# Two Mamba directions and a mixture of experts on one core: all tasks of a chunk in new slots, the B rows copied by ScalarE, masked expert weights on VectorE

## The chip, the cores and the metric

One core of one Trainium2 chip runs the whole program in one launch. The time is the device time of an execution in microseconds; the median of three runs is 4747.02 us (4744.63 to 4750.57). The core's engines are TensorE (PE), VectorE (DVE), ScalarE (ACT), GpSimd (POOL) and SyncE (SP), each with its own instruction queue, which it works off in order.

## The reference

The input x has 4 sequences of 2048 positions with 256 features. A forward and a backward Mamba block read it (the backward one in reversed order). Their outputs go through a common projection, x is added, and a layer norm follows. Then comes a layer with a shared expert and 8 routed experts, of which the two with the highest logits count at each position, and a second residual and layer norm. Shortened:

```python
xi, z = split(x @ in_W.T)                       # 512 channels each
xc = silu(causal_conv4(xi) + conv_b)
x_dbl = xc @ xproj_W.T                          # 16 columns for dt, 16 for B, 16 for C
dt = softplus(x_dbl[:, :16] @ dt_W.T + dt_b)
h[t] = exp(dt[t] * A) * h[t-1] + (dt[t] * xc[t]) * B[t]     # 512 channels x 16 states
y = sum_n(h * C) + xc * D
out = (y * silu(z)) @ out_W.T

x = layernorm(x + concat(out_fwd, flip(out_bwd)) @ proj_W.T + proj_b)

logits = x @ routing_W.T + expert_bias
combine = where(logit is one of the top 2, sqrt(softplus(logits)), 0)
routed = sum_e combine[e] * (silu(x @ rW1[e] + rb1[e]) @ rW2[e] + rb2[e])
x = layernorm(x + silu(x @ sW1 + sb1) @ sW2 + sb2 + routed)
```

Everything is float32.

## The kernel before

**Windows and steps.** A sequence is cut into 4 chunks of 512 positions; 4 sequences and 2 directions make 32 windows. A window is one chunk of one direction, and has 64 steps. A step is one `tensor_tensor_scan` on VectorE over 512 positions (L897): its 128 partitions hold 32 channels with 4 of the 16 states each. The scan needs dA = exp(dt*A), which ScalarE makes with one `Exp` (L622), and u = dt*x*B. Four steps are a group. In steps 0 and 1 of a group VectorE multiplies u itself (L878, `u_vec`, in PSUM) from B rows that lie in PSUM (`b_ps`); for steps 2 and 3 GpSimd makes both u in one instruction (`times_b`, L741, `u_pool`), and ScalarE puts dA into PSUM (`da_pool`). When the four scans of a group are done, GpSimd multiplies the four h by the C rows (`times_c`, L752, `p`), and TensorE sums p over the states into the bank `y` (`add_up`, L1093). So a window has 16 groups.

**The rings between the engines.** h has 8 buffers: the scans of group g may start when times_c of group g-2 is done. p has 2 groups of buffers: times_c of group g waits for add_up of group g-2. da_vec has 3 buffers and da_pool 2: the `Exp` of a step waits for the scan three (or two) steps of its kind earlier, so that ScalarE can be some 4 steps ahead of VectorE. u_vec is one buffer, b_ps two banks.

**What else runs in a window.** While the scans of one window run, the inputs of the next are made (`front`): x0 to x3 and z0 to z3 are the input projection's products in TensorE (L993), c0 to c3 the convolution as four products with diagonal weights (L984), xp, dt0 to dt3 the small projections, w0 to w3 copies of xc by TensorE for dt*x. All of them go through the one PSUM bank `fb`: ScalarE empties it (X, V, Z, XP, D, in capitals), for w VectorE (dx0 to dx3, L803), and the next task may only then begin. SX and SZ are one `Silu` each over 2048 columns (L524, L528), SP the `Softplus` (L532). For each change of the function's table ScalarE has an ACT_TABLE_LOAD. The last window's y is gated (`gate`, L811), multiplied by out_W (`project`, L1008) and staged (L562). From the second sequence on (24 of the 32 windows) each window also takes 256 positions of the finished sequence before it through the expert layer (`expert`): a1, a2 add the parts on GpSimd, n0 to n3 are the norms, tr a transpose, lg the logits, q1 to q7 the ranking of the 8 logits (VectorE, L842 to L856), up0 to up4 and h0 to h8 the hidden layers, sp, p1 (L722) and p2 (L726) the weights, ct and cb0 to cb3 their spreading over the partitions (L1047, L1055), m0 to m3 the product with the hidden values (L862), dn0 to dn4 the second product (L1071), s2 its addition (L866). After the last window a tail does 8 such units for the last sequence, four at a time, phase by phase (`TAIL`).

**What sets the order.** Tables written out by hand: `PE_SLOTS`, `ACT_SLOTS`, `DVE_SLOTS`, `POOL_SLOTS` for the next window's inputs, `MOE_PE`, `MOE_ACT`, `MOE_DVE`, `MOE_POOL` for the expert layer, `PROJ_PE` and `PROJ_ACT` for the projection. An entry (s, name) means: this engine issues the task right after its own instructions of step s. A slot is a place in one engine's queue, not a time. The functions `front`, `expert` and `project` carry the waits. SP issues every DMA in the order of its function `window`: B and C rows (`load_b`, `load_c`), dt and dt*x over all partitions (`load_spread`, two DMAs of 1 MB), the next inputs and weights (`load_front`), results.

## Time and profile before

| | us |
|---|---|
| median of 3 runs | 4747.02 |
| the profiled execution | 4752.86 |
| its span, first to last instruction | 4751.1 |
| until the first window starts on VectorE | 100.3 |
| first window | 137.9 |
| 7 further windows without expert work | 884.3 (126.3 each) |
| 23 windows with expert work | 3218.4 (139.9 each) |
| last window (no next inputs) | 126.5 |
| from its last scan to the end | 283.7 |

The boundaries are the starts of L903, VectorE's first instruction in a window; the last boundary is the last scan's end. In the profile a row of instructions has start and duration in us; a bracket behind it is the time for which the engine was idle before, and whose instruction ended that. Durations of neighbours overlap a little, since an engine's instructions are pipelined; where a spacing is meant it is the difference of two starts. A row of stretches has, behind its bounds: its length, the busy us (and instructions) of PE, PE's weight loads, DVE, ACT and POOL, PE's granted clock as a share of 2.4 GHz, the DMA engines' busy share, and GB/s. The chain of work that ended last is shared by PE with 38%, DVE with 20%, POOL with 19% and ACT with 10% of the span; no engine holds it for long.

### The profile page before, as it was taken

The page shows a single profiled execution, that of the slowest core. Times are in us where ns is not written, and L with a number is a line of the kernel's source. Part 1 is how long each engine was busy: PE and PEld are TensorE (multiplying, and loading weights), DVE is VectorE, ACT ScalarE, POOL GpSimd, SP SyncE. Part 2 cuts the span into 40 slices and gives each one's busy share as a digit, 9 for nine tenths or more (in the row PEclk, how much of TensorE's full clock was granted, in tenths as well). Part 3 has the DMA queues.
Part 4 walks back from the last instruction along what each step waited for, and adds up shares of the span by engine and source line. Part 5 has one row for each costly group of instructions (what it writes and reads, how often), then busy time and mean ns, then how long its engine had stood idle before and what let it go on. Part 6 is the DMA issues. An engine that isn't in the chain of part 4 may idle for free.

```text
span 4751.1 us, 42186 instructions
## 1 busy us (share of the span) xinstructions
PE 3928.7 (83%) x12818; PEld 1702.1 (36%) x12818; DVE 3683.2 (78%) x4072; ACT 2505.5 (53%) x4085; POOL 3809.4 (80%) x1677
## 2 busy tenths in 40 slices
PE   6788888877888888888888888888888888887787
PEld 2222222222333333333333333333333333333466
DVE  1788888888888888788888888888888888889611
ACT  2555555555555555555555555555555556554422
POOL 1788888888988888898888898888889888889721
PEclk8888888888898899898899989889998889998777
DMA  3233333234433332334343343333334334324300
GB/s 138 111 131 131 117 130 125 105 115 150 153 142 138 141 140 106 146 143 158 122 156 128 114 153 142 139 140 140 117 143 146 147 128 151 138 102 153 108 0 18
DMA packets 169433, 606.46 MB, mean 128 GB/s; under 512 B 16731, under 2 KB 66917, under 8 KB 121590
## 3 DMA queue, kind: packets, MB, share of 16 engines
q1 hardware_dynamic: 169206, 603.77, 34.7%
q8 instruction: 101, 1.65, 0.1%
q14 instruction: 126, 1.03, 0.1%
HBM read 508.81 MB, written 94.90 MB: 127 GB/s over the span
## 4 chain that ended last, share of the span: by engine, by line
PE 38%; DVE 20%; POOL 19%; issue 12%; ACT 10%; DMA 1%; DVEq 0%; SPq 0%; POOLq 0%; ACTq 0%
POOL p L752 10%; DVE h L897 10%; PE fb L984 6%; PE fb L993 6%; PE mb L1071 5%; POOL u_pool L741 5%; DVE u_vec L878 4%; PE y L1093 4%; PE mb L1008 3%; PE fb L977 3%; PE b_ps L1081 2%; ACT da_pool L622 2%; DVE small L856 1%; ACT xc L524 1%; DVE small L848 1%
## 5 line engine op out<-in xcount | busy, mean ns | idle before, releaser
L752 POOL TENSOR_TENSOR p<-h,c_rows 128x2048 f32<-128x2048 f32 x512 | 2315.3, 4522 | 569.8 <-DVE h L897 569.5
L897 DVE TENSOR_TENSOR_SCAN h<-da_vec,state,u_vec 128x512 f32<-128x512 f32 x1024 | 1310.5, 1280 | 417.5 <-ACT da_vec L622 305.7
L897 DVE TENSOR_TENSOR_SCAN h<-da_pool,state,u_pool 128x512 f32<-128x512 f32 x1024 | 1265.5, 1266 | 200.0 <-ACT da_pool L622 193.0
L741 POOL TENSOR_TENSOR u_pool<-spread,b_rows 128x1024 f32<-128x1024 f32 x512 | 1209.3, 2362 | 47.9 <-DMA spread<-dtx_d 47.9
L622 ACT ACTIVATE da_pool<-spread,a_neg 128x512 f32<-128x512 f32 x1024 | 698.9, 683 | 738.0 <-DVE h L897 737.2
L1081 PE MATMUL b_ps<-b_rows,ident 128*128 128x512 f32 x1024 | 635.7, 707 | 188.4 <-DVE u_vec L878 187.2
L622 ACT ACTIVATE da_vec<-spread,a_neg 128x512 f32<-128x512 f32 x1024 | 722.2, 717 | 86.7 <-DVE h L897 86.3
L1093 PE MATMUL y<-p,fold 128*32 128x512 f32 x4112 | 648.6, 709 | 138.0 <-POOL p L752 137.9
L878 DVE TENSOR_TENSOR u_vec<-b_ps,spread 128x512 f32<-128x512 f32 x1024 | 704.8, 688 | 17.0 <-PE b_ps L1081 1.8
L993 PE MATMUL fb<-x_t,fw 128*128 128x512 f32 x1024 | 516.8, 628 | 60.4 <-ACT zs L554 30.4
L984 PE MATMUL fb<-xi,fw 128*128 128x512 f32 x1024 | 471.1, 602 | 93.3 <-ACT xi L547 69.7
L1081 PEld LDWEIGHTS b_ps<-b_rows,ident 128*128 128x128 f32 x1024 | 195.0, 210 | 477.0 <-DVE u_vec L878 305.0
L984 PEld LDWEIGHTS fb<-xi,fw 128*128 128x128 f32 x1024 | 188.5, 191 | 346.8 <-issue 218.2
L993 PEld LDWEIGHTS fb<-x_t,fw 128*128 128x128 f32 x1024 | 186.6, 196 | 344.3 <-issue 234.1
L1093 PEld LDWEIGHTS y<-p,fold 128*32 128x32 f32 x4112 | 87.0, 116 | 608.0 <-issue 312.1
L1008 PE MATMUL mb<-out_w,zs 128*128 128x256 f32 x1056 | 261.6, 391 | 2.3 <-ACT stage L562 1.4
L1071 PE MATMUL mb<-wbuf,hid 128*128 128x256 f32 x864 | 243.7, 440 | 0.0
L1008 PEld LDWEIGHTS mb<-out_w,zs 128*128 128x128 f32 x1056 | 193.5, 191 | 89.7 <-issue 66.0
L1041 PE MATMUL mb<-large,wbuf 128*128 128x256 f32 x864 | 216.3, 391 | 6.5 <-DVE small L831 6.5
L973 PE MATMUL fb<-xc,ident 128*128 128x512 f32 x256 | 166.3, 735 | 65.1 <-DVE dt L803 64.4
L1055 PE MATMUL mb<-thin,ident 9*128 9x256 f32 x384 | 154.3, 537 | 69.0 <-DVE hid L862 69.0
L1071 PEld LDWEIGHTS mb<-wbuf,hid 128*128 128x128 f32 x864 | 185.7, 223 | 66.8 <-issue 37.7
(266 smaller groups left out, 3632.7 us busy)
## 6 DMA issues: line engine op xcount, KB each, us to landing
spread<-dt_d SPq DMA_DIRECT2D x128, 1024.0 KB, 6.2
spread<-dtx_d SPq DMA_DIRECT2D x128, 1024.0 KB, 8.3
fw<-in_fw SPq DMA_DIRECT2D x33, 2048.0 KB, 10.3
wbuf<-in_w SPq DMA_DIRECT2D x49, 1152.0 KB, 7.4
b_rows<-bc SPq DMA_DIRECT2D x32, 1024.0 KB, 5.0
dt_d<-dt SPq DMA_DIRECT2D x32, 1024.0 KB, 5.1
dtx_d<-dt SPq DMA_DIRECT2D x128, 256.0 KB, 2.0
c_rows<-bc SPq DMA_DIRECT2D x128, 256.0 KB, 3.7
```

The lines of the kernel that those rows point to most:

```text
L622: nc.scalar.activation(out, dt_s[:, i % 2, s % 4, :], ACT.Exp, scale=a_neg[:, win.d, s:s + 1]).then_inc(s_exp, 1)
L741: nc.gpsimd.tensor_tensor(u_pool[:, at:at + 2, :], dtx_s[:, i % 2, 2:4, :], b_rows[:, e, q:q + 1, :].broadcast_to([P, 2, T]), ALU.mult).th ...
L752: nc.gpsimd.tensor_tensor(p[:, to:to + 4, :], h[:, at:at + 4, :], c_rows[:, q:q + 1, :].broadcast_to([P, 4, T]), ALU.mult).then_inc(s_mul, 1)
L878: nc.vector.tensor_tensor(u_vec[:, :], b_ps[s // 4 % 2][:, :], dtx_s[:, i % 2, s % 4, :], ALU.mult).then_inc(s_u_vec, 1)
L897: nc.vector.tensor_tensor_scan(h[:, s % RING, :], da, u, state[:, win.d, s:s + 1], ALU.mult, ALU.add).then_inc(s_scan, 1)
L984: mm = nc.tensor.matmul(fb[:, :], conv_d[:, i, k, :], xi[:, i % 2, k:k + T], start=(k == 0), stop=(k == TAPS - 1))
L993: mm = nc.tensor.matmul(fb[:, :], in_w[:, k, col:col + P], x_t[:, k, :], start=(k == 0), stop=(k == 1))
L1008: mm = nc.tensor.matmul(mb[:, 0:DM], zs[:, pd, k, t * P:(t + 1) * P], out_w[:, pd, k, :], start=(k == 0 and pd == 1), stop=(k == NT - 1))
L1041: mm = nc.tensor.matmul(ex.mb[:, (e % 2) * UNIT:(e % 2 + 1) * UNIT], w1[:, k, e, :], ex.x1_t[:, k, :], start=(k == 0), stop=(k == 1))
L1071: mm = nc.tensor.matmul(out, ex.hid[:, e - 1, t * P:(t + 1) * P], w2[:, e - 1, :], start=False, stop=(e == EALL))
L1081: nc.tensor.matmul(b_ps[g % 2][:, :], ident[:, :], b_rows[:, e, g % 4, :], start=True, stop=True).then_inc(s_b_ps, 1)
L1093: mm = nc.tensor.matmul(y[SUB * c:SUB * (c + 1), :], fold[:, :], p[:, 4 * (g % P_GROUPS) + c, :], start=False, stop=(q == 3))
```

## The change

1. The B rows get into the `b_ps` banks by a ScalarE copy instead of a TensorE product with the identity: one copy after the `Exp` of step 1 of each group, 16 per window.
2. All tables are new. x0 and c0 of the next window's inputs are issued in slots 59 and 62 of the window before (`following`); each ScalarE slot is 5 to 7 steps behind the TensorE slot whose bank it empties, where it was 3 before; z1 to z3 are spread to slots 34 to 45. SZ leaves the slot of SH (46) and goes to 53. n2, n3 and the POOL tasks before them move into the next window.
3. The ranking on VectorE: q1 to q6 and q8 are `scalar_tensor_tensor`; the comparisons come per 128 positions (four of 64 columns), `is_equal` takes the place of `is_ge` and a subtraction, and q8 compares and multiplies in one instruction, in place of q7 on VectorE and p2 on GpSimd.
4. SP: the store of dt goes behind the third `load_spread`, `load_front` behind the `load_spread` of the next window, the result stores between the stage stores. In the tail sp comes after h6 and h7.

```diff
 PE_SLOTS = table(
-    (0, "x0"), (3, "c0"), (5, "x1"), (7, "c1"), ..., (17, "z0"), (18, "z1"),
-    (20, "xp"), (24, "dt0"), (25, "dt1"), (28, "dt2"), (29, "dt3"), (32, "z2"), (33, "z3"),
+    (-5, "x0"), (-2, "c0"), (1, "x1"), (3, "c1"), ..., (15, "c3"), (19, "z0"),
+    (22, "xp"), (26, "dt0"), (28, "dt1"), (30, "dt2"), (32, "dt3"), (34, "z1"), (37, "w0"), (40, "z2"), ...
 ACT_SLOTS = table(
-    (3, "X0"), (6, "V0"), (8, "X1"), ..., (18, "V3"), (19, "Z0"), (20, "Z1"), (20, "SX"), (24, "XP"), ...
+    (1, "X0"), (5, "V0"), (7, "X1"), ..., (22, "V3"), (22, "SX"), (25, "Z0"), (28, "XP"), ...
...
+            def b_to_psum(win, g, off):
+                if g == 0:
+                    act.wait_ge(s_b, win.at(s_b, 16, off - 1))
+                act.wait_ge(s_u_vec, win.at(s_u_vec, 2 * ((g - 2) % GROUPS) + 2, off if g >= 2 else off - 1))
+                e = win.d if off == 0 else win.nd
+                nc.scalar.copy(b_ps[g % 2][:, :], b_rows[:, e, g % 4, :]).then_inc(s_b_ps, 1)
...
+                    if s % 4 == 1:
+                        g = s // 4 + 1
+                        if g < GROUPS or not win.last:
+                            b_to_psum(win, g % GROUPS, g // GROUPS)
...
-                        if s // 4 + 1 < GROUPS or not win.last:
-                            b_to_psum(win, (s // 4 + 1) % GROUPS, (s // 4 + 1) // GROUPS)
...
+                    if after:
+                        for name in PE_SLOTS.get(s - STEPS, ()):
+                            front(after, name)
...
-                elif name == "p2":
-                    op = nc.gpsimd.tensor_tensor(ex.comb[:, :, 0:NEXP], ..., ex.chosen[:, :, :], ALU.mult)
...
+                        out, cmp = (ex.cmp_gt, ALU.is_gt) if k in "13" else (ex.cmp_eq, ALU.is_equal)
+                        op = stt(out[:, t, :, :], other, 1.0, own, ALU.mult, cmp)
...
+                        if name == "q5":
+                            op = stt(same, same, 1.0, before[:, :], ALU.mult, ALU.mult)
...
+                            dve.wait_ge(ex.m_pool, win.unit(ex.m_pool, MPOOL_AT["p1"]))
+                            op = stt(ex.comb[:, :, 0:NEXP], ex.rank[:, :, :], 1.5,
+                                     ex.root[:, :].rearrange("p (t e) -> p t e", t=2), ALU.is_lt, ALU.mult)
```

TensorE's queue before, across the end of one window with expert work and the start of the next. `mb` takes the experts' products, `fb` the next inputs (`xi` the convolution), `y` the sums:

```order
L1071 MATMUL mb<-wbuf,hid 128x256 x9
L1081 MATMUL b_ps<-b_rows,ident 128x512
L1093 MATMUL y<-p,fold 32x512 x4
L1081 MATMUL b_ps<-b_rows,ident 128x512
L1093 MATMUL y<-p,fold 32x512 x4
L993 MATMUL fb<-x_t,fw 128x512 x2
L984 MATMUL fb<-xi,fw 128x512 x4
L1081 MATMUL b_ps<-b_rows,ident 128x512
```

And in the changed kernel, from the end of the experts' product (L1097) on:

```order
L1097 MATMUL mb<-wbuf,hid 128x256 x8
L1019 MATMUL fb<-x_t,fw 128x512 x2
L1110 MATMUL y<-p,fold 32x512 x4
L1010 MATMUL fb<-xi,fw 128x512 x4
L1110 MATMUL y<-p,fold 32x512 x4
L1019 MATMUL fb<-x_t,fw 128x512 x2
L1010 MATMUL fb<-xi,fw 128x512 x4
L1110 MATMUL y<-p,fold 32x512 x4
```

The b_ps products are gone. x0 stands ahead of the sum of the old window's group 13, c0 ahead of that of group 14, and c1 ahead of that of group 15, which the gate at step 5 of the new window needs.

ScalarE's queue before, at steps 18 to 23 of the same kind of window (`xc` 128x512 is V3, `zs` are Z0 and Z1, `xc` 128x2048 is SX):

```order
L550 ACTIVATE xc<-fb,conv_b 128x512
L569 ACTIVATE state<-h,carry 128x4
L622 ACTIVATE da_pool<-spread,a_neg 128x512
L554 COPY zs<-fb 128x512
L622 ACTIVATE da_vec<-spread,a_neg 128x512
L554 COPY zs<-fb 128x512
L524 ACT_TABLE_LOAD
L524 ACTIVATE xc<-xc 128x2048
L585 COPY large<-mb 128x512
L622 ACT_TABLE_LOAD
L622 ACTIVATE da_vec<-spread,a_neg 128x512
```

And changed, steps 20 to 23 (`stage` is the third staging, `large` 128x256 are n0 and n1):

```order
L573 COPY stage<-mb 128x256
L599 ACTIVATE large<-large,small 128x256 x2
L641 ACTIVATE da_vec<-spread,a_neg 128x512
L589 COPY b_ps<-b_rows 128x512
L641 ACTIVATE da_pool<-spread,a_neg 128x512
L561 ACTIVATE xc<-fb,conv_b 128x512
L535 ACT_TABLE_LOAD
L535 ACTIVATE xc<-xc 128x2048
L580 ACTIVATE state<-h,carry 128x4
L641 ACT_TABLE_LOAD
L641 ACTIVATE da_pool<-spread,a_neg 128x512
```

The two zs copies no longer stand between V3 and SX, and a b_ps copy has come in.

VectorE's queue before, at steps 21 to 25, where the ranking stands (`small<-small` are its instructions, in this order q1 and q2, q3, q4):

```order
L811 TENSOR_TENSOR zs<-y,zs 128x512
L831 TENSOR_TENSOR small<-mb,router_b 128x16
L897 SCALAR_TENSOR_TENSOR h<-da_pool,state,u_pool 128x512
L842 TENSOR_TENSOR small<-small 128x128 x2
L897 SCALAR_TENSOR_TENSOR h<-da_pool,state,u_pool 128x512
L846 TENSOR_TENSOR small<-small 128x128
L878 TENSOR_TENSOR u_vec<-b_ps,spread 128x512
L897 SCALAR_TENSOR_TENSOR h<-da_vec,state,u_vec 128x512
L848 TENSOR_TENSOR small<-small,before 128x128
```

And changed, steps 22 to 26:

```order
L858 TENSOR_TENSOR small<-mb,router_b 128x16
L923 SCALAR_TENSOR_TENSOR h<-da_pool,state,u_pool 128x512
L870 SCALAR_TENSOR_TENSOR small<-small 128x64 x2
L904 TENSOR_TENSOR u_vec<-b_ps,spread 128x512
L923 SCALAR_TENSOR_TENSOR h<-da_vec,state,u_vec 128x512
L870 SCALAR_TENSOR_TENSOR small<-small 128x64 x2
L904 TENSOR_TENSOR u_vec<-b_ps,spread 128x512
L923 SCALAR_TENSOR_TENSOR h<-da_vec,state,u_vec 128x512
L874 SCALAR_TENSOR_TENSOR small<-small,before 128x128
```

The ranking starts a step later and in smaller pieces; its operands lie in SBUF as before. (The scan L897, in a profile TENSOR_TENSOR_SCAN, has the same name in these rows as the new instructions.)

## Rows read from the trace of the kernel before

**Rows 1.** Stretches: 7 windows without, 23 with experts, the last, the end.

```profile
238.20:1122.50 884.30, 707.09 (x2052) 231.22 (x2048) 732.60 (x743) 487.02 (x770) 774.11 (x281) 0.86 0.34 127
1122.50:4340.90 3218.40, 2730.78 (x9154) 1190.44 (x9150) 2661.91 (x2923) 1784.18 (x2920) 2739.69 (x1197) 0.91 0.38 138
4340.90:4467.40 126.50, 92.39 (x310) 40.53 (x310) 116.48 (x124) 58.97 (x104) 114.88 (x43) 0.77 0.33 115
4467.40:4751.10 283.70, 230.16 (x888) 181.27 (x888) 58.43 (x169) 77.83 (x145) 70.98 (x101) 0.78 0.07 24
```

**Rows 2.** Waits in 1122.5 to 4340.9: us in total, times, longest us.

```profile
POOL p L752 <- DVE h L897: 419.9, 148, 10.4
DVE h L897 <- ACT da_vec L622: 219.9, 70, 5.8
DVE h L897 <- ACT da_pool L622: 138.3, 92, 2.6
DVE large L866 <- PE mb L1071: 75.7, 23, 3.3
DVE small L831 <- PE mb L1027: 26.6, 23, 2.1
```

**Rows 3.** Timeline of GpSimd in the window 2661.5 to 2801.7.

```profile
2719.52 4.54 POOL L752 TENSOR_TENSOR p<-h,c_rows 128x2048 f32<-128x2048 f32 x1 [8.74 <-DVE h L897]
...
2755.00 4.53 POOL L752 TENSOR_TENSOR p<-h,c_rows 128x2048 f32<-128x2048 f32 x1
...
2761.81 4.53 POOL L752 TENSOR_TENSOR p<-h,c_rows 128x2048 f32<-128x2048 f32 x1
```

**Rows 4.** Timeline of ScalarE in that window.

```profile
2708.52 1.28 ACT L524 ACT_TABLE_LOAD   x1
2709.82 1.91 ACT L524 ACTIVATE xc<-xc 128x2048 f32<-128x2048 f32 x1
...
2712.22 1.28 ACT L622 ACT_TABLE_LOAD   x1
```

**Rows 5.** Timeline of VectorE in that window.

```profile
2714.27 1.28 DVE L897 TENSOR_TENSOR_SCAN h<-da_vec,state,u_vec 128x512 f32<-128x512 f32 x1 [5.75 <-ACT da_vec L622]
...
2721.57 2.65 DVE L848 TENSOR_TENSOR small<-small,before 128x128 f32<-128x128 f32 x1
...
2731.05 2.71 DVE L856 TENSOR_SCALAR small<-small 128x16 f32<-128x16 f32 x1
...
2738.01 0.68 DVE L878 TENSOR_TENSOR u_vec<-b_ps,spread 128x512 f32<-128x512 f32 x1
...
2744.48 0.68 DVE L878 TENSOR_TENSOR u_vec<-b_ps,spread 128x512 f32<-128x512 f32 x1
```

**Rows 6.** Groups of VectorE from 4480 to 4751 (busy us, mean ns of one).

```profile
L848 DVE TENSOR_TENSOR u_pool<-u_pool,before 128x128 f32<-128x128 f32 x8 | 2.3, 292 | 0.3
```

**Rows 7.** The stretch 2752.8 to 2756.5, columns as in rows 1.

```profile
2752.80:2756.50 3.70, 3.70 (x10) 0.83 (x11) 3.28 (x4) 0.35 (x1) 3.70 (x2) 0.50 0.97 403
```

**Rows 8.** Timeline of TensorE: the sum of a group at two places.

```profile
2708.67 1.06 PE L1093 MATMUL y<-p,fold 128*32 128x512 f32 x8
...
2752.79 1.94 PE L1093 MATMUL y<-p,fold 128*32 128x512 f32 x8 [2.34 <-POOL p L752]
```

**Rows 9.** SP's issues in that window.

```profile
2738.18 0.51 SPq L384 DMA_DIRECT2D spread<-dt_d  x1
...
2743.96 0.68 SPq L395 DMA_DIRECT2D fw<-in_fw  x1
```

**Rows 10.** The page's DMA issues: count, KB each, median us to landing.

```profile
fw<-in_fw SPq DMA_DIRECT2D x33, 2048.0 KB, 10.3
```

**Rows 11.** The chain that ended last, in the end part.

```profile
4523.61 2.91 POOL u_pool L722
```

**Rows 12.** Timeline of ScalarE in the end part.

```profile
4522.02 1.28 ACT L590 ACT_TABLE_LOAD   x1
...
4528.07 0.84 ACT L601 ACTIVATE zs<-u_vec,b 128x256 f32<-128x256 f32 x2 [0.89 <-PE u_vec L1041]
```

More of the change, by code:

```diff
@@ L262, in neighbour, with following @@
             if not 2 * NCH <= k < 2 * NCHUNK:
+                return None
+            return Window(k // 2, k % 2, k // 2 // NCH, k // 2 % NCH)
+        def following(win):
+            k = 2 * win.j + win.d + 1
+            if k >= 2 * NCHUNK - 1:
                 return None
@@ L456, in window @@
                 gone, next_one = neighbour(win, -1), neighbour(win, 1)
+                part_store(win, 0)
                 if gone:
                     unit_store(gone)
-                for t in range(4):
-                    part_store(win, t)
+                part_store(win, 1)
+                part_store(win, 2)
                 load_spread(win, 2, 0)
+                part_store(win, 3)
                 if not win.last:
@@ L464, in window @@
                     load_b(win)
-                    keep_dt(win)
                 load_spread(win, 3, 0)
                 if not win.last:
-                    load_front(win)
-                    keep_dtx(win, 0)
+                    keep_dt(win)
                 if experts:
@@ L472, in window @@
                 if not win.last:
-                    for i in range(1, NT):
-                        keep_dtx(win, i)
+                    keep_dtx(win, 0)
+                    keep_dtx(win, 1)
                     load_spread(win, 0, 1)
+                    load_front(win)
+                    keep_dtx(win, 2)
+                    keep_dtx(win, 3)
                     for q in range(2):
@@ L764, in window @@
                             front(win, name)
+                    if gone:
+                        for name in MOE_POOL.get(STEPS + s, ()):
+                            expert(gone, name)
                     if experts:
@@ L786, in rest_of_it @@
             def rest_of_it():
+                for name in ("g2", "e2", "r2", "k2"):
+                    expert(neighbour(Window(NCHUNK, 0), -1), name)
                 pool.wait_ge(s_scan, Window(NCHUNK, 0).at(s_scan, STEPS, -1))
@@ L833, in expert @@
                 elif kind == "q":
-                    other = ex.logit[:, :, :].unsqueeze(2).broadcast_to([P, 2, NEXP, NEXP])
-                    own = ex.logit[:, :, :].unsqueeze(3).broadcast_to([P, 2, NEXP, NEXP])
                     f = "p t e o -> p (t e o)"
-                    gt, ge = ex.cmp_gt[:, :, :, :].rearrange(f), ex.cmp_ge[:, :, :, :].rearrange(f)
-                    if name in ("q1", "q2"):
+                    gt, same = ex.cmp_gt[:, :, :, :].rearrange(f), ex.cmp_eq[:, :, :, :].rearrange(f)
@@ L840, in expert @@
+                    stt = nc.vector.scalar_tensor_tensor
+                    if int(k) <= 4:
                         dve.wait_ge(ex.m_dve, win.unit(ex.m_dve, MDVE_AT["lg"]))
-                        out, cmp = (ex.cmp_gt, ALU.is_gt) if name == "q1" else (ex.cmp_ge, ALU.is_ge)
-                        op = nc.vector.tensor_tensor(out[:, :, :, :], other, own, cmp)
+                        t = (int(k) - 1) // 2
+                        other = ex.logit[:, t, :].unsqueeze(1).broadcast_to([P, NEXP, NEXP])
+                        own = ex.logit[:, t, :].unsqueeze(2).broadcast_to([P, NEXP, NEXP])
+                        out, cmp = (ex.cmp_gt, ALU.is_gt) if k in "13" else (ex.cmp_eq, ALU.is_equal)
+                        op = stt(out[:, t, :, :], other, 1.0, own, ALU.mult, cmp)
@@ L1124, in _ @@
             w0 = Window(None, 1)
-            for s in range(STEPS):
-                for name in PE_SLOTS.get(s, ()):
+            for s in sorted(PE_SLOTS):
+                for name in PE_SLOTS[s]:
                     front(w0, name)
@@ L1142, in _ @@
             pe.wait_ge(s_set_dve, 7)
-            b_to_psum(w0, 0, 1)
+            for s in range(-STEPS, 0):
+                for name in PE_SLOTS.get(s, ()):
+                    front(Window(0, 0, 0, 0), name)
             def rest_of_it():
```

75 lines of the change are left out of this document (32 added, 43 removed), and 2 rows, old and new, of the table PE_SLOTS.

## The prediction

> **What bounds the kernel now.** I read the stretches first [rows 1], and the reader should divide. One window with experts takes 3218.4/23 = 139.9 us, one without 884.3/7 = 126.3. In the first kind GpSimd is busy 2739.7/23 = 119.1 us. So no engine fills a window, and GpSimd is nearest to it.
>
> Second, the waits [rows 2]. GpSimd waits for scans 419.9/23 = 18.3 us per window. VectorE waits 219.9 + 138.3 us for ScalarE's exponentials, 75.7 for dn4 in front of s2, 26.6 for the logits: 460.5/23 = 20.0 us. Without these its own queue would take 139.9 - 20.0 = 119.9 us, about GpSimd's 119.1. VectorE waits for ScalarE or TensorE, and GpSimd for VectorE.
>
> Third, timelines, for where. Undisturbed, a group costs GpSimd 2761.81 - 2755.00 = 6.81 us [rows 3] and VectorE 2744.48 - 2738.01 = 6.47 [rows 5]. The largest stall is at 2714: VectorE waited 5.75 us for an exponential [rows 5], since ScalarE stood in Z0, Z1 and SX, each behind TensorE, and then in two table loads and the Silu, 1.28 + 1.91 + 1.28 [rows 4]; GpSimd waited 8.74 us for the scan behind it [rows 3].
>
> Fourth, the ranking. q4 (L848) took 2.65 us and q7 (L856) 2.71 [rows 5], where L848 in the end part takes 0.29 [rows 6]. GpSimd's times_c stood beside q4 from 2719.52 for 4.54 us [rows 3]; q4 began at 2721.57 and ended at 2724.22, 0.16 us after it. It waited out the other engine.
>
> **The change, part by part.**
>
> *B copies.* TensorE loses 16 products per window, each in size about a group's sum, 1.06 us at full clock and 1.94 where it is granted half [rows 7, 8]: 17 to 31 us of its queue. ScalarE gets 16 copies of 512 columns. No row shows a copy into PSUM; from below 0, when it falls into idle time, from above a quarter of the Silu over 2048 columns, 1.91/4 = 0.48, plus 0.2 of start: 0.7, or 11 us. ScalarE is busy 1784.2/23 = 77.6 us [rows 1], so even 89 fits. The copy waits for the second u_vec of the group before, and the exponential behind it for a later scan, so it delays nobody: 0.
>
> *Slots.* ScalarE can be 4 steps ahead of VectorE, TensorE in a GpSimd-bound window runs level with it. A ScalarE slot 3 behind the TensorE slot therefore arrives too early and waits, with all exponentials behind it; one 5 to 7 behind finds its bank full. That removes most of the 358 us of exponential waits. s2 has eight steps behind m3 where it had seven beside one product fewer: its 3.3 us go. n2 and n3 no longer hold GpSimd at the window's end.
>
> What is late next? I walked one window, each group of VectorE starting when times_c two groups earlier is done. GpSimd's extras (119.1 - 16 x 6.81 = 10.1 us) lie early, but for p1; VectorE's lie late: steps 36 to 63 have 7 x 6.47 plus two gates, four dx, four m at 0.6, s2 and statistics 1.5, in all 52.8 us against GpSimd's 7 x 6.81 = 47.7. The h buffers let VectorE lead by 2 x 6.81 - 6.47 - 4.5 = 2.6 us, so GpSimd must wait 52.8 - 47.7 - 2.6 = 2.5 us there. Bound without any stall: 119.1 - 0.2 (p2) + 2.5 = 121.4. In a window without experts it is 16 x 6.81 + 2.3 of halo copies = 111.3.
>
> *Stalls that stay.* c1 now stands ahead of the sum that the gate at step 5 needs: about 1.2 us. The logits come 0.7 us late in the walk. From xp to D3, where every task goes from TensorE to ScalarE and back, the chain has some 18 us in 12 steps of 1.7: D3 and the Softplus with its two loads (4.5 us) just reach step 39. SZ apart from SH adds two loads, 2.6 us on ScalarE, inside its lead. Much of this falls where GpSimd is behind anyhow. And TensorE, less filled, will run more stretches at half clock, as at 2752.8 (granted 0.50, GpSimd's last times_c awaited for 2.34 us before) [rows 7, 8]; cb, w and z in slots 37 to 50 then take twice as long. Bounds 0 and 6 us, taken 2.0 in both kinds.
>
> *Ranking.* Alone, eight instructions of at most 0.29 us [rows 6] take 2.2 us; before, 2.65 + 2.71 and five of 0.29 took 6.8 [rows 5, 6]. So 4.6 us less on VectorE: 115.3, under the bound. But all new ones except the reduction read two operands in SBUF, as L848 did, and in a full window GpSimd is never idle beside them. Walked through: q1 waits out a times_b (1.5 us), q2 slips in behind it or waits a times_c (4.5), q3 to q6 meet one or two more (2 each), q8 one short wait. VectorE loses 5 to 7 us there and GpSimd, which had 1.3 us in hand, 4 to 5.6. Bounds 0 (the new form does not wait) and 9 (nearly each meets a times_c of 4.5, thinned because GpSimd goes idle as VectorE falls behind). Taken 5.0, nearest to L848's own 2.65 - 0.29 = 2.4 twice.
>
> The Trainium skill has this as a rule ("SBUF — State Buffer", section "Who interferes with whom"): a VectorE instruction with two inputs in SBUF is shut out by a GpSimd instruction that reads SBUF, until that ends. The trace agrees for L848. By the rule the sum above holds; without it the first rival below would.
>
> A second rule speaks against SZ apart from SH: "ScalarE: Activation LUTs", section "What ACT_TABLE_LOAD costs", adds a drain of 1.38 us to each load. By it ScalarE would be blocked for 7.2 us at SZ, longer than its lead, and every window would be some 2 us longer. The trace does not agree: the Silu begins 1.30 us after its load [rows 4].
>
> *DMAs.* load_front now stands behind load_spread of the next window, which waits for step 48. The same pair exists before: first spread at 2738.18, fw issued at 2743.96 and landed 10.3 later, so 16.1 us after the spread [rows 9, 10]. Steps 48 to 59, where x0 stands, take 11 x 1.72 = 18.9: in time by 2.8 us, 0. The dt store moves behind the third load_spread and is awaited by dx0 at step 39; what it costs lies inside the 2.0.
>
> *The end.* sp moves behind h6, h7. ScalarE's load for it began at 4522.02, the last h7 ended at 4528.91 [rows 12]: 6.9 us later, and behind it stand four p1 of 2.91 [rows 11] in the chain. It comes in both rounds: 13.8 less eight p2 on GpSimd, about 0.3 each: 283.7 + 11.3 = 295.
>
> *Sum.* With experts 121.4 + 5.0 + 2.0 = 128.4; without 111.3 + 2.0 = 113.3. Until the first window 100.3, unchanged. First window 137.9 - 13 = 125. Seven: 793. Twenty-three: 2953. The last, 126.5, has no next inputs to wait for and was already near GpSimd's 114.9: 121. End 295. Together 4387 us of span. The profiled execution lies 1.8 above its span and the median of the runs 5.8 below that execution: 4383.
>
> **Rivals.**
>
> *The new form does not wait for GpSimd.* For it: it is another instruction form, and the scan, which has that form too, never shows such a wait, though with one SBUF input of 512 columns. Against: L848's wait fits the operands, not the form. 24 x 5.0 = 120 less, and some 8 for stalls that overlap less queue: 4255.
>
> *The handshake stays.* Each of 21 tasks goes through one bank, TensorE now waits for ScalarE, and behind it wait y's sums. For: half-clock stretches double the products, and the chain xp to D3 has no slack. Against: TensorE is relieved by 17 us. With 6 us of stalls in place of 2 and 3 more where they do not overlap: 31 x 5 = 155: 4540.
>
> *Slower: the weights for x0 come late.* x0 stands in slot 59 and X0 in ScalarE's slot 1 with all exponentials behind it. If what is issued from step 48 on lands late, every window stalls at its start. To lose, 4753 - 4389 = 364 us in 31 windows, the landing would have to be 11.7 us behind X0's turn, some 17 us later than 16.1. DMA is at 0.38 of its capacity [rows 1]; that speaks against it.
>
> *The stalls only move.* The bank is still the limit, and the windows keep their 140: 4747.
>
> **Chances.** Forecast 0.53; no port wait 0.24; handshake 0.17; late weights 0.04; only moved 0.02. About 0.2% is what a measurement of this kernel tells from no change. Faster 0.94, same 0.01, slower 0.05. The forecast's own range, from its terms, is 4320 to 4460. The range of 8 in 10 reaches to the first rival and into the second: 4245 to 4545.
>
> **What would show it.** Right: windows of 127 to 130 and 112 to 115 us, GpSimd busy over 90% of them; the wait of p for h under 6 us per window, and mostly behind steps 23 to 28; L870, L874, L876 with means over 0.5 us, ending just behind an instruction of L773 or L762 on GpSimd; VectorE's s2 no longer waiting; an end part of 290 to 300. Wrong: ranking instructions of 0.3 us beside a busy GpSimd (first rival); exponentials late at steps 36 to 40 or at the window's start, with fb's tasks ahead of them (second and third); GpSimd idle over 12 us per window.

## The result and the profile after

| us | forecast | before | after |
|---|---|---|---|
| median | 4383 | 4746.60 | 4606.81 |
| lowest to highest, 4 runs each | 4245 to 4545 | 4744.63 to 4750.57 | 4603.60 to 4609.40 |
| until the first window | 100.3 | 100.3 | 97.6 |
| first window | 125 | 137.9 | 126.7 |
| each of 7 without experts | 113.3 | 126.3 | 117.2 |
| each of 23 with experts | 128.4 | 139.9 | 136.4 |
| last window | 121 | 126.5 | 125.4 |
| end part | 295 | 283.7 | 300.6 |

The change makes the kernel faster, by the ratio 0.9704 (interval 0.9687 to 0.9721); its time is 224 us above the forecast. Of the 221 us by which the spans differ (4607.6 against the forecast's 4387), 23 x 8.0 = 184 lie in the windows with experts, 27 in the seven without, 10 in the last window and the end part. Of all executions below one stands apart, of the first kernel with one-input reductions: 16097 us where its three others took 4445 to 4446; its ratio leaves that one out.

The four stretches of [rows 1] in the changed kernel, same columns:

```profile
224.30:1044.80 820.50, 612.53 (x1825) 204.93 (x1824) 729.82 (x744) 547.25 (x882) 775.22 (x281) 0.83 0.37 138
1044.80:4181.60 3136.80, 2593.82 (x8416) 1141.47 (x8414) 2668.64 (x2946) 2042.82 (x3332) 2733.65 (x1170) 0.85 0.39 141
4181.60:4307.00 125.40, 76.73 (x282) 37.50 (x282) 115.36 (x125) 66.69 (x116) 114.47 (x42) 0.70 0.31 114
4307.00:4607.60 300.60, 234.01 (x888) 183.59 (x888) 58.23 (x178) 78.29 (x146) 70.59 (x97) 0.76 0.06 21
```

GpSimd has the work that was forecast (2733.65/23 = 118.9 us per window), but is idle for 17.5 us of each, where 9.5 had been allowed. For what it and VectorE wait, in the second stretch (us in total, times, longest), answers to [rows 2]:

```profile
POOL p L773 <- DVE h L923: 225.2, 91, 4.9
...
POOL small L748 <- ACT small L609: 151.2, 23, 7.4
...
DVE zs L838 <- PE y L1110: 136.6, 67, 4.4
...
DVE h L923 <- ACT da_pool L641: 67.6, 36, 2.4
```

The exponentials, 219.9 + 138.3 us in [rows 2], are down to some 70; that step was right. Two long waits are new. The gates (L838) wait 5.9 us per window for TensorE's sums, and p1 (L748) waits 6.6 for the Softplus (L609), which the forecast prices in the end part alone.

### The profile page after: what moved, and what is told of

It reads as the page before. It is cut to its first block and busy times, and to the rows that moved or that the text cites. A ratio compares the mean times of both kernels' runs of the same rounds, so it can differ in the third digit from the quotient of the medians.

```text
span 4607.6 us, 40673 instructions
## 1 busy us (share of the span) xinstructions
PE 3668.4 (80%) x11794; PEld 1620.8 (35%) x11794; DVE 3685.4 (80%) x4104; ACT 2842.1 (62%) x4643; POOL 3804.2 (83%) x1645
## 5 line engine op out<-in xcount | busy, mean ns | idle before, releaser
L1019 PE MATMUL fb<-x_t,fw 128*128 128x512 f32 x1024 | 576.0, 690 | 216.2 <-ACT xc L561 130.0
L1010 PE MATMUL fb<-xi,fw 128*128 128x512 f32 x1024 | 521.2, 656 | 153.7 <-ACT xi L558 153.7
L1019 PEld LDWEIGHTS fb<-x_t,fw 128*128 128x128 f32 x1024 | 199.4, 210 | 551.3 <-issue 254.5
L589 ACT COPY b_ps<-b_rows 128x512 f32<-128x512 f32 x512 | 300.6, 587 | 112.9 <-DVE u_vec L904 109.4
L999 PE MATMUL fb<-xc,ident 128*128 128x512 f32 x256 | 201.8, 881 | 211.6 <-ACT zs L565 183.9
L1010 PEld LDWEIGHTS fb<-xi,fw 128*128 128x128 f32 x1024 | 205.2, 208 | 454.6 <-issue 242.9
L1067 PE MATMUL mb<-large,wbuf 128*128 128x256 f32 x864 | 272.0, 466 | 80.9 <-ACT hid L620 80.9
L1034 PE MATMUL mb<-out_w,zs 128*128 128x256 f32 x1056 | 299.5, 433 | 2.3 <-ACT stage L573 1.4
L1034 PEld LDWEIGHTS mb<-out_w,zs 128*128 128x128 f32 x1056 | 222.7, 218 | 106.5 <-issue 73.5
L1097 PE MATMUL mb<-wbuf,hid 128*128 128x256 f32 x864 | 260.0, 463 | 0.0
L1067 PEld LDWEIGHTS mb<-large,wbuf 128*128 128x128 f32 x864 | 185.4, 226 | 211.5 <-ACT hid L620 102.1
L838 DVE TENSOR_TENSOR zs<-y,zs 128x512 f32<-128x512 f32 x129 | 88.1, 683 | 194.9 <-PE y L1110 194.9
L1097 PEld LDWEIGHTS mb<-wbuf,hid 128*128 128x128 f32 x864 | 196.8, 235 | 77.9 <-issue 43.7
```

The lines of the kernel that those rows point to most:

```text
L589: nc.scalar.copy(b_ps[g % 2][:, :], b_rows[:, e, g % 4, :]).then_inc(s_b_ps, 1)
L1010: mm = nc.tensor.matmul(fb[:, :], conv_d[:, i, k, :], xi[:, i % 2, k:k + T], start=(k == 0), stop=(k == TAPS - 1))
L1019: mm = nc.tensor.matmul(fb[:, :], in_w[:, k, col:col + P], x_t[:, k, :], start=(k == 0), stop=(k == 1))
L1034: mm = nc.tensor.matmul(mb[:, 0:DM], zs[:, pd, k, t * P:(t + 1) * P], out_w[:, pd, k, :], start=(k == 0 and pd == 1), stop=(k == NT - 1))
L1067: mm = nc.tensor.matmul(ex.mb[:, (e % 2) * UNIT:(e % 2 + 1) * UNIT], w1[:, k, e, :], ex.x1_t[:, k, :], start=(k == 0), stop=(k == 1))
L1097: mm = nc.tensor.matmul(out, ex.hid[:, e - 1, t * P:(t + 1) * P], w2[:, e - 1, :], start=False, stop=(e == EALL))
```

## Experiments: the two new waits

**c1 and z0 one slot later.** At step 5 the gate needs the sum of group 15. TensorE at that place, then VectorE, then GpSimd's times_c of group 15 (a bracket is the idle time before, and who ended it):

```profile
2414.36 1.98 PE L1019 MATMUL fb<-x_t,fw 128*128 128x512 f32 x4 [2.11 <-ACT xc L561]
2418.33 3.67 PE L1010 MATMUL fb<-xi,fw 128*128 128x512 f32 x8 [1.99 <-ACT xi L558]
2421.93 1.07 PE L1110 MATMUL y<-p,fold 128*32 128x512 f32 x8
```

```profile
2423.06 0.69 DVE L838 TENSOR_TENSOR zs<-y,zs 128x512 f32<-128x512 f32 x1 [2.14 <-PE y L1110]
```

```profile
2410.28 4.54 POOL L773 TENSOR_TENSOR p<-h,c_rows 128x2048 f32<-128x2048 f32 x1 [1.06 <-DVE h L923]
```

The first row is x1, the second c1. c1 waits 1.99 us for ScalarE's X1 and takes 3.67, and the sum, whose input was there at 2414.82, stands behind it and begins at 2421.93. The forecast counted a part of c1's own time (1.2 us), not the wait that the sum inherits. At step 21 z0 stands ahead of the sum in the same way, but it waits for nothing: TensorE works without a pause there, here in the window before the one above, and the sum inherits the projection's time (L1034) and z0's (L1019):

```profile
2315.88 1.99 PE L1034 MATMUL mb<-out_w,zs 128*128 128x256 f32 x8
2317.71 1.88 PE L1019 MATMUL fb<-x_t,fw 128*128 128x512 f32 x4
2319.52 1.06 PE L1110 MATMUL y<-p,fold 128*32 128x512 f32 x8
```

```profile
2320.66 0.69 DVE L838 TENSOR_TENSOR zs<-y,zs 128x512 f32<-128x512 f32 x1 [4.44 <-PE y L1110]
```

```diff
-    (1, "x1"), (3, "c1"), ..., (15, "c3"), (19, "z0"),
+    (1, "x1"), (4, "c1"), ..., (15, "c3"), (20, "z0"),
```

> The changed kernel with c1 in TensorE's slot 4 in place of 3 and z0 in 20 in place of 19, so that in the queue both stand behind the sum of their group and not ahead of it. Theory A (the gates at steps 5 and 21 wait 2.2 and 4.1 us for y in windows without experts, since the sums stand behind c1 and z0, which wait for ScalarE; that is the loss in these windows): windows without experts from 117.2 to 113 to 115, those with experts 1 to 3 us shorter, in all 4520 to 4570. Theory B (the gates' waits lie where GpSimd is behind): under 0.5 us per window, 4590 to 4610.

Measured: 4520.82 us (4504.4 to 4526.2), ratio 0.9517 (0.9495 to 0.9538): 86 us less than the changed kernel. Windows without experts 112.4, with experts 134.3. VectorE's waits in the latter:

```profile
DVE h L923 <- POOL p L773: 127.2, 87, 2.8
DVE small L858 <- PE mb L1053: 52.0, 23, 2.6
...
DVE zs L838 <- PE y L1110: 13.7, 23, 0.7
```

Theory A. Without experts this was the whole error: 112.4 against the forecast's 113.3. The two moves were not run apart.

**p1 behind the Softplus.** The change moved the Softplus to ScalarE's slot 38 and left p1 in GpSimd's slot 33:

```profile
2490.57 2.93 POOL L748 TENSOR_TENSOR small<-small,half 128x16 f32<-128x16 f32 x1 [6.31 <-ACT small L609]
```

VectorE stands behind the same Softplus and its two table loads. First an exponential comes late, then dx0's product w0, for w0 goes through the bank that ScalarE's Z1 (slot 40) empties:

```profile
2492.72 1.28 DVE L923 TENSOR_TENSOR_SCAN h<-da_pool,state,u_pool 128x512 f32<-128x512 f32 x1 [2.35 <-ACT da_pool L641]
2495.98 0.69 DVE L830 TENSOR_TENSOR dt<-fb,dt 128x512 f32<-128x512 f32 x1 [1.98 <-PE fb L999]
```

The edit moves p1 and what hangs on it, q8 and ct:

```diff
-MOE_POOL: (33, "p1")   MOE_DVE: (40, "q8")   MOE_PE: (41, "ct")
+MOE_POOL: (35, "p1")   MOE_DVE: (42, "q8")   MOE_PE: (43, "ct")
```

> The changed kernel with GpSimd's p1 in slot 35 in place of 33, q8 in 42 in place of 40, ct in TensorE's slot 43 in place of 41; nothing else. Theory A (p1 stands in GpSimd's queue ahead of the point at which ScalarE's sp, moved from slot 33 to 38, can be done; 151.2 us of waiting in 23 windows are lost time): the wait of p1 for sp falls from 6.6 us per window to under 1, and 4 to 6 us of a window go: 4460 to 4515 us. Theory B (VectorE would have held GpSimd up in these microseconds anyway, by exponentials late at steps 38 to 41 and by the port): the wait only turns into waits of p for h, and the time stays above 4570.

Measured: 4568.7 us (4564.2 to 4577.6), ratio 0.9628 (0.9613 to 0.9642). The window with experts is 134.6, 1.8 us shorter. GpSimd's waits in this kernel:

```profile
POOL p L773 <- DVE h L923: 320.2, 147, 4.8
...
POOL small L748 <- ACT small L609: 1.5, 3, 0.5
```

p1's 150 us are gone and 95 of them came back in front of times_c: mostly theory B. The wait stood where GpSimd is ahead of VectorE anyway; of its 6.5 us per window 1.8 were won, with ct two slots later as well.

The other way to the same end: the Softplus in ScalarE's slot 33 in the windows, and ahead of h4 in the windows and the end part. The kernel before had it one pair later, between h5 and h6.

> The changed kernel with ScalarE's sp in slot 33, as before the change, in place of 38, and in the tail again ahead of the hidden layers that follow it (here ahead of h4, h5); p1 stays in slot 33. sp no longer shares the Softplus table with SP and takes two loads more (2.6 us on ScalarE). Theory A: the same 6.6 us of p1's wait go, less something for the two loads; windows with experts 130 to 133 us; the end part comes back from 300.6 towards 284 to 290: 4460 to 4530. Theory B: windows stay at 135 or more, and only the end part gains: 4580 to 4600.

Measured: 4589.66 us (4580 to 4600), ratio 0.9663 (0.9643 to 0.9684). p1's wait is gone here too, and GpSimd's wait in front of times_c rises from 225.2 to 385.1 us, by all of it. The windows with experts stay at 137.1 (theory B), the end part falls to 269.0. Where GpSimd's p1 stand in the end part: first the kernel before (last scan at 4467.4, the first p1 of each round), then the changed kernel (4307.02), then this one (4329.48); start, duration, what:

```profile
4523.61 2.91 POOL u_pool L722
...
4650.02 2.91 POOL u_pool L722
```

```profile
4370.97 11.48 POOL u_pool L748 x4
...
4506.51 11.49 POOL u_pool L748 x4
```

```profile
4378.09 11.49 POOL u_pool L748 x4
...
4497.49 11.49 POOL u_pool L748 x4
```

Behind the last scan the first round's p1 come at 56.2 us before the change, at 63.9 in the changed kernel and at 48.6 here, the second's at 182.6, 199.5 and 168.0. So two pairs of hidden layers cost 15 to 16 us per round, and the one pair of the change 7.7 in the first round, where the forecast took 6.9, and 9.2 more in the second.

## Experiments: the ranking

The new instructions do wait for GpSimd. VectorE and GpSimd at the same time in the changed kernel:

```profile
2460.97 4.84 DVE L870 SCALAR_TENSOR_TENSOR small<-small 128x64 f32<-128x64 f32 x2
...
2467.72 0.27 DVE L874 SCALAR_TENSOR_TENSOR small<-small,before 128x128 f32<-128x128 f32 x1
```

```profile
2458.90 4.51 POOL L773 TENSOR_TENSOR p<-h,c_rows 128x2048 f32<-128x2048 f32 x1
2463.37 2.35 POOL L762 TENSOR_TENSOR u_pool<-spread,b_rows 128x1024 f32<-128x1024 f32 x1
```

q3 begins 2.07 us after times_c and ends with it (2463.41), q4 ends (2465.81) with times_b behind it (2465.72). q5, at 2467.72, finds GpSimd idle and takes 0.27. The groups over the windows with experts (busy us, mean ns):

```profile
L870 DVE SCALAR_TENSOR_TENSOR small<-small 128x64 f32<-128x64 f32 x92 | 123.5, 1382 | 0.0
...
L881 DVE SCALAR_TENSOR_TENSOR small<-small 128x16 f32<-128x16 f32 x23 | 24.4, 1062 | 0.0
L874 DVE SCALAR_TENSOR_TENSOR small<-small,before 128x128 f32<-128x128 f32 x23 | 6.1, 267 | 0.0
L876 DVE SCALAR_TENSOR_TENSOR small<-small 128x128 f32<-128x128 f32 x23 | 6.1, 266 | 0.0
```

The five comparisons pay (q1 to q4, q8), q5 and q6 do not: the forecast's walk had them pay too.

Two inputs in SBUF are not the only case. q7 of the kernel before, a `tensor_scalar` with one input of 16 columns, waits too: the one of [rows 5] ends at 2733.76, with the times_c that GpSimd had begun at 2729.21 (until 2733.72). Its mean in the windows, then in the end part:

```profile
L856 DVE TENSOR_SCALAR small<-small 128x16 f32<-128x16 f32 x23 | 62.2, 2704 | 0.0
```

```profile
L856 DVE TENSOR_SCALAR u_pool<-u_pool 128x16 f32<-128x16 f32 x8 | 1.4, 175 | 0.3
```

**One-input reduction in their place** (q1 to q6 and q8 in the windows each become the same `tensor_reduce` over 128 columns, so ranking and masking are left out):

> The changed kernel, in which q1 to q6 and q8 of the windows are replaced by the reduction of q7 (one input in SBUF, 0.26 us); the ranking and the masking of the weights are left out, all waits and places stay. It measures what the two SBUF inputs cost beside GpSimd: (123.5 + 24.4)/23 = 6.4 us of VectorE per window where 1.3 would do. Theory A (those 5 us are on the path beside p1's wait): windows 4 to 5 us shorter, 4485 to 4520. Theory B (sp's time is set by TensorE and ScalarE, so a faster VectorE only makes GpSimd wait longer at p1): 0 to 1.5 us per window, 4570 to 4607, with p1's wait risen by 3 us or more.

Measured: 4445.75 us (4445 to 4446), ratio 0.9366 (0.9350 to 0.9382), below theory A's range. The windows with experts are 129.5, 6.9 us shorter. L865 are the replacements and q7:

```profile
L865 DVE TENSOR_REDUCE small<-small 128x16 f32<-128x128 f32 x184 | 49.0, 267 | 1.6
```

No waits are left at the ranking. It took 166 us of VectorE in the changed kernel (the four rows, and 6.0 for q7) and takes 49.0 here, 5.1 us less per window; the window gains 6.9. GpSimd's idle time shows both parts: in front of times_c it falls from 225.2 to 110.8 us, 5.0 per window, and in front of p1 from 151.2 to 105.3, another 2.0. The walk's "VectorE loses 5 to 7" was right, and the 5.0 for the window too low by 1.9.

**The form of the instruction.** q1 to q6 as `tensor_tensor`, the operands the same:

> The changed kernel with q1 to q4, q5's product and q6's sum as tensor_tensor in place of scalar_tensor_tensor, the operands the same. Theory A (two operands in SBUF make an instruction wait for GpSimd, in either form): 4607 within 12 us, and the comparisons keep a mean of 1.2 to 1.5 us. Theory B (the form with a scalar is the slow one, or waits longer): the comparisons fall under 1 us, and the time by 40 us or more.

Measured: 4611.40 us (4594.5 to 4617.5), ratio 0.9716 (0.9700 to 0.9733).

```profile
L870 DVE TENSOR_TENSOR small<-small 128x64 f32<-128x64 f32 x92 | 127.2, 1422 | 0.0
```

Theory A: 1422 ns in this form, 1382 in the other.

**Two comparisons in place of four.**

```diff
-    # t = 0, 1: 64 columns each, greater and equal
-    op = stt(out[:, t, :, :], other, 1.0, own, ALU.mult, cmp)
+    # both row tiles in one instruction of 128 columns; q3, q4 are gone
+    op = nc.vector.tensor_tensor(out[:, :, :, :], other, own, cmp)
```

> The changed kernel with two comparisons over both halves (tensor_tensor, 128 columns, as before the change) in place of four over 64 columns; both stand behind step 23, q3 and q4 are gone, the rest of the ranking stays. Theory A (each instruction with two SBUF inputs that is issued while GpSimd works waits until that instruction's end: q3 and q4, 2.5 + 2.4 us, go, q1 and q2 find the gap before times_c as now): windows with experts 3 to 5.5 us shorter, 4480 to 4540. Theory B (the tensor_tensor form waits longer than the new form, or q5 and q6 take the waits over): under 1.5 us, 4570 to 4610.

Measured: 4484.89 us (4477 to 4506.6), ratio 0.9461 (0.9431 to 0.9491): 122 us less than the changed kernel, 130.8 per window. Theory A. The two comparisons of 128 columns take 19.5 us in all, the four of 64 took 123.5, so columns are not what is paid for. Two things changed at once, though: there are fewer instructions, and none stands behind step 24 any more; neither was tried alone. A part moved to q5 and q6 behind them, which now take 39.7 us where they took 12.2.

**Are p1 and the ranking one stall?** Both edits, p1 later (with q8 and ct) and one-input:

> The changed kernel with p1 in slot 35, q8 in 42 and ct in 43, and q1 to q6 and q8 of the windows replaced by the reduction of q7 (ranking and masking left out). Theory A (the port's waits and p1's wait cover each other: with the first gone p1's 4.6 us are bare): windows with experts from 129.5 to 125 to 126.5, 4345 to 4380. Theory B (the two are independent, p1 is worth the 1.8 us that it gave alone): 127.7 and 4395 to 4410.

Measured: 4415.1 us (4409 to 4416), ratio 0.9297 (0.9284 to 0.9311); 127.9 per window, theory B, 5 us above its range. p1's move is worth 1.6 us per window beside the one-input ranking and 1.8 alone: they are independent.

## Experiments: the B copies

The B copies alone, in the kernel before with its old slots:

```diff
-    nc.tensor.matmul(b_ps[g % 2], ident, b_rows[:, e, g % 4, :])   # TensorE, step 4g
+    nc.scalar.copy(b_ps[g % 2], b_rows[:, e, g % 4, :])            # ScalarE, behind Exp of step 4g + 1
```

> The kernel before, with only the B rows' copies moved from TensorE to ScalarE (after the exponential of step 1 of each group); its slots and its ranking stay. The prediction put this part at 0, from 0 to a gain by a shorter TensorE queue. Theory A: in the old slots ScalarE waits for TensorE at steps 11 to 22; TensorE loses 1 us per group there, so 1 to 3 us of a window go: 4650 to 4715. Theory B: ScalarE's own queue gets 0.5 us per group longer in just these steps and gives it back: 4735 to 4770.

Measured: 4733.97 us (4728.7 to 4736.7, 8 runs), ratio 0.9973 (0.9963 to 0.9984). 13 us. The seven windows without experts are 3.0 us shorter each (123.3), those with experts are not (140.05).

And the changed kernel with the products back on TensorE:

> The changed kernel with the B rows' copies back on TensorE, at the head of each group's slots; all new slots and the ranking stay. Theory A (in the new slots TensorE is late at the gates and in fb's chain, so 1 us per group more in its queue is paid in full or in part): windows 2 to 5 us longer, 4670 to 4760. Theory B (as in the old slots, where the move alone gave 0.1 us in windows with experts and 3 in those without): 4605 to 4640.

Measured: 4713.25 us (4709 to 4718), ratio 0.9929 (0.9914 to 0.9943): 106 us slower than the changed kernel. Without experts 120.8, with 139.2. VectorE's waits in the latter:

```profile
DVE zs L823 <- PE y L1104: 174.4, 69, 3.3
DVE u_vec L889 <- PE b_ps L1092: 80.4, 42, 3.1
```

Theory A. In the new slots TensorE's queue holds tasks that wait for ScalarE, and the products stand behind them; u_vec then waits 3.5 us per window, and the gates 7.6 instead of 5.9. In the old slots VectorE stood at exponentials, with the copies (331.4 us) nearly as without (358.2). The forecast's zero held for the copies alone. The copies and the rest of the change are worth most of their gain only together (the rest without the copies: 33 us; the copies without the rest: 13; both: 140).

## Experiments: do the parts add up?

**Bound and stalls by themselves.** Sums first and one-input reduction (ranking and masking left out) leave just the forecast's 121.4 + 2.0:

> The changed kernel with the sums first (c1 in TensorE's slot 4, z0 in 20) and the one-input reduction in place of q1 to q6 and q8 in the windows, so that the ranking and the masking are left out. The prediction's bound and the stalls that stay, without its two other terms: 121.4 + 2.0 = 123.4 us per window with experts. Theory A (bound and stalls were sized right): 123 to 125 us per window, 4607 - 86 - 161 - 23 x 3 = 4290, range 4275 to 4315. Theory B (the two edits only add up): 136.4 - 2.1 - 6.9 = 127.4 us per window, 4607 - 86 - 161 = 4360, range 4345 to 4380; then 4 us of the bound or of the stalls were missed.

Measured: 4360.99 us (4357.7 to 4364.3), ratio 0.9186 (0.9171 to 0.9202); 127.3 per window. Theory B. GpSimd's waits:

```profile
POOL small L748 <- ACT small L609: 105.4, 23, 4.9
POOL p L773 <- DVE h L929: 65.6, 55, 2.6
```

7.4 us per window, where 2.5 + 2.0 had been taken. The times_c part, 2.9, is near the 2.5 of the bound. p1 has 4.6, where 2.0 were left for all stalls. The other 1.0 us of the 8.5 in which GpSimd is idle are gaps of under a microsecond each, for which the sum has no term.

**All three gains together** (p1 later, sums first, ranking in two), and the same with p1 where it was:

> The three edits that each gained time on the changed kernel, together: p1 two slots later (38.0 us alone), c1 and z0 one TensorE slot later (86.0 us alone), the ranking's four comparisons as two instructions over both row tiles (121.9 us alone). Theory A (each removes its own stall, and GpSimd's queue, 119 us per window with experts, is not yet reached): they add up, 4606.8 - 38.0 - 86.0 - 121.9 = 4361, range 4350 to 4385, windows with experts 126 to 128 us, without 111 to 113. Theory B (the stalls cover one another, GpSimd catches up with what the others lose): under two thirds of the sum is left, 4440 or more.

> As the run before, with p1 where the changed kernel has it. Theory A (additive): 4606.8 - 86.0 - 121.9 = 4399, range 4385 to 4415. Theory B (p1's wait for sp is the last that stands when the others are gone): p1 then costs its whole 6 us per window, so this kernel is 100 us or more slower than the one with p1 later. Theory C: with the others gone, p1's wait is covered wholly, and the two kernels are within 10 us.

Measured: 4421.44 us (4413.9 to 4423.8), ratio 0.9309 (0.9296 to 0.9323), and 4388.79 (4379.0 to 4401.3), ratio 0.9245 (0.9222 to 0.9267). Two together add up, with 10 us to spare, and one more makes it 33 us slower, 60 above its expectation, which none of the theories had. With p1 later, VectorE's wait at m0 to m3 for TensorE rises from 14.1 us to 33.1 over the 23 windows, 0.8 of the 1.0 us lost per window: p1's shift took ct with it, from slot 41 to 43. That ct is the cause was not tried by itself. The rest of the 33 us lies in the last window (126.7 against 122.1) and the end part (303.8 against 300.6).

**The Softplus between.** Slot 34, ahead of h4 and h5, also in the end part; p1 in slot 35, then in 33:

> The three edits together, and the Softplus ahead of h4 and h5 again (ScalarE slot 34), in the windows and in the end part, p1 in GpSimd's slot 35. Theory A: the end part is 25 to 35 us shorter, as it was with the Softplus put back alone, and the windows lose under 0.5 us each, since p1 has one slot of slack: 15 to 35 us faster than with the Softplus in slot 38, 4330 to 4350. Theory B: the order in the window matters (h4 to h7 then end later, and the windows lose 1 us or more each): no faster than with slot 38.

> The sums first and the ranking in two, the Softplus in ScalarE's slot 34 ahead of h4 and h5 in the windows and the end part, p1 in GpSimd's slot 33 as in the changed kernel. With p1 in slot 35 this gave 4399.7, with the Softplus in 38 and p1 in 33 4388.8. Theory A (p1's place in slot 33 is worth 1 us per window, and the end part 22 us): 4389 - 22 = 4367, range 4355 to 4380. Theory B (the gain of slot 33 was the wait behind sp in 38 itself, which held GpSimd where it would have waited for the scan later): no better than with p1 in 35, 4390 to 4405.

Measured: 4399.68 us (4396.1 to 4402.6), ratio 0.9266 (0.9252 to 0.9280), and 4413.34 (4406.2 to 4432.7), ratio 0.9301 (0.9277 to 0.9324). The end part is 276 us in both, 25 less than with the Softplus in slot 38. With p1 in slot 35 the windows stay as they were (130.0 against 129.9), and the kernel is 22 us faster than the three together (theory A in the difference, though not in the time). With p1 in 33 they are longer, 130.3 against 128.9, which is more than the end part brings (theory B, 8 us above its range). Apart from SP the Softplus needs two table loads of its own: ScalarE is busy 2103.07 us instead of 2043.77 over the 23 windows, 2.6 more in each, and VectorE's wait for da_pool's exponentials rises from 9.8 to 34.9 us, 1.1 per window. That this is the whole loss was not tried.

**The two waits that VectorE has left.** In the two-together kernel VectorE still waited for the logits (L858) and for TensorE in front of dx0 (L830):

```profile
DVE small L858 <- PE mb L1052: 49.6, 23, 2.5
DVE dt L830 <- PE fb L998: 45.0, 23, 2.0
```

> The sums first and the ranking in two comparisons (4388.8 us), and VectorE reads the logits one slot later (23) and gives dx0 two slots later (41). In that kernel VectorE waited 2.2 us per window for the logits and 2.0 for TensorE in front of dx0. Theory A (bare stalls): 2 to 4 us per window go, 4390 - 23 x 3 = 4320, range 4295 to 4345. Theory B (GpSimd is behind at those places anyhow, or the waits only move to the next task): under 1 us per window, 4370 to 4395.

Measured: 4495.71 us (4482.8 to 4500.3), ratio 0.9463 (0.9447 to 0.9480), 107 us slower than the two together; both theories fell. The two moves apart:

> The sums first and the ranking in two (4388.8 us), with dx0 two VectorE slots later (41) and the logits where they were. Both moves together gave 4495.7. Theory A (dx0 frees the bank fb for z2, so TensorE waits 2.2 us longer per window in front of z2, and the experts' tasks ct and cb queued behind it make VectorE's m0 late): most of the loss is here, 4470 to 4500. Theory B (the logits' move did it): 4370 to 4400.

> The same with the logits one VectorE slot later (23) and dx0 where it was. Theory A (the logits' wait was bare): 4388.8 less up to 23 x 1.5 us, 4350 to 4390. Theory B (the logits read later let TensorE and ScalarE, which wait for them, fall behind, or put the ranking beside more of GpSimd's work): 4420 or more.

dx0 alone: 4494.87 us (4486.7 to 4523.1), ratio 0.9479 (0.9446 to 0.9512). The logits alone: **4375.07 us** (4366.8 to 4377.0), ratio 0.9210 (0.9195 to 0.9226), 14 us below the two together, with intervals of the ratio that overlap. TensorE's waits in the two-together kernel, then with dx0 later, and VectorE's in the latter:

```profile
PE fb L1018 <- DVE dt L830: 29.2, 23, 1.4
```

```profile
PE fb L1018 <- DVE dt L830: 83.7, 23, 3.8
```

```profile
DVE h L922 <- POOL p L773: 185.6, 85, 3.8
DVE hid L887 <- PE mb L1080: 59.1, 43, 1.9
```

dx0 empties fb, so z2 (L1018) waits 3.6 us per window instead of 1.3, and the experts' products behind it in TensorE's queue reach m0 to m3 late, 2.6 us instead of 0.6. The window is 4.3 us longer. The wait in front of dx0 did not even go (41.3 us, from 45.0), since w0 is not there earlier; only the bank is free later.

## Why the prediction was wrong

- *Direction, and where the time goes*: right. The exponential waits fell from 358 us to some 70, GpSimd's work is 118.9 us per window, the DMAs cost nothing. Of the signs of being right, GpSimd's wait in front of times_c is 9.8 us per window (named: under 6), it is busy 87% (over 90), and s2 still waits 1.2. Of the signs of being wrong, one is there: GpSimd is idle 17.5 us per window (over 12). An exponential also comes late at step 39 (2.35 us in the row above), but behind the Softplus and not behind tasks of fb.
- *"VectorE waits for the new form as for the old"*: right, against its first rival. The Trainium skill's rule ("SBUF — State Buffer", section "Who interferes with whom") agrees with the rows: q3 ends with times_c, q4 with times_b, and the one-input reduction does not wait. The price was 6.9 us per window (7.1 between the runs with the sums first) instead of 5.0: **+2.1**. It fell on q1 to q4 and q8 alone.
- *"c1 ahead of the sum: about 1.2 us ... taken 2.0 in both kinds"*: this step failed. The sum inherits c1's wait for ScalarE with c1's whole time, and at the second gate the projection's and z0's time. **+4.8** without experts, **+2.0** with. It is the mechanism of the handshake rival, "behind it wait y's sums", at two gates.
- *The other "stalls that stay"*: this step failed too. With the sums' stall gone the windows took 127.3 instead of "121.4 + 2.0" = 123.4: **+3.9**. The bound's own wait came out (2.9 for 2.5). What did not is *"D3 and the Softplus ... just reach step 39. Much of this falls where GpSimd is behind anyhow"*: GpSimd waits 4.6 us at p1 for the Softplus behind it, where all stalls had 2.0. That p1 would wait was in the tables (slots 33 and 38) and in no term. But moving p1 away gave only 1.8 us, so which of the waits around the Softplus costs the 3.9 us is open. The forecast's half-clock stretches of TensorE and the two more table loads of SZ were not tried either.
- These are the 8.0 us: 2.1 + 2.0 + 3.9. Each term is the difference of two profiled executions; the four executions with the sums first lie 22 us apart, 0.7 per window, and a term is not surer than that.
- *B copies: 0*. Right in the old slots, wrong in the new (106 us). The products cost 436.1/23 = 19.0 us of TensorE per window, inside the forecast's 17 to 31. The forecast counted TensorE's relief in the walk, so this did not move the sum.
- *The end, +11.3*: measured +16.9. The term for the order of sp, 6.9 per round, was 7.7 in the first round and 9.2 in the second.

The best kernel run, 4375 us (windows of 128.7 and 111.3, end part 299.4), has nearly the stretch lengths that were forecast, 128.4, 113.3 and 295. That is chance: it has other slots and another ranking than the kernel of the forecast, and in its windows GpSimd still waits 3.7 us at p1.

What stays open: what costs the 3.9 us, why a shorter ranking on VectorE takes 2.0 us from p1's wait besides, and whether the two table loads are all that the Softplus's earlier place costs.

## What to carry to other kernels

When a task that waits is put into an in-order queue, what stands behind it inherits the wait: for each slot that moves, find the next instruction in that queue on which a busy engine depends, and price the moved task at its wait plus its length, not at its length. A wait seen in the profile is worth removing only if its engine is late there; moving p1 off a 6.5 us wait gave 1.8, and moving dx0 two slots later, with 2.0 us of wait in front of it, cost 4.3, because it released a PSUM bank later. Where instructions can each wait out another engine's, count instructions and not columns: here four comparisons of half the size cost more than two, one slot apart.
